# A router's experts chosen from shifted logits, its bias as a matmul row, and the second inversion one tile later

### What does this kernel compute?

```python
h = layernorm(word_emb[ids] + pos_emb + type_emb[types]) * gamma + beta   # 2048 tokens, D = 192
h = h + attention(layernorm(h)) @ w_proj + b_proj                        # 16 sequences of 128, 12 heads
x = layernorm(h)
pc = softmax(x @ Wsc + bsc); pmax_c = max(pc); route_c = argmax(pc)      # 4 common experts
dropped = rank of the token in its expert, by falling pmax_c, >= 512     # capacity N / 4
common = ffn[route_c](x) * pmax_c / pmax_c
pu = softmax(x @ Wsu + bsu); pmax_u, route_u likewise                    # 4 unique experts
unique = ffn[route_u](x) * pmax_u / pmax_u
h = h + common + dropped * unique       # ffn: gelu(x @ W1 + b1) @ W2 + b2, width 768
```

### What does the change do?

- The router's bias is a row of the weights against a row of ones in the transposed tokens, and no DVE addition follows. The router's matmuls write to another bank and stand elsewhere in PE's order, and the semaphores between them and their neighbours are others.
- The choice of expert is made from the shifted logits (those that are 0), without the softmax; the softmax's sums and reciprocals follow while PE counts.
- Tiles of each expert are counted by comparisons with multiples of 128, in place of adding, casting and shifting; the slot is summed straight to integers, and compared as integers. In the first pass every token is valid, so `valid`, `tokv` and `scv` are left out of it, and one of the two products of one-hots is made by POOL. The experts' numbers of the tiles are worked out behind the one-hots. `idx_in` is read from the bank of the inversion itself.
- The second inversion and what follows it stand at tile 12, and the numbers of the 15 unique tiles are looked up three at a time in tiles 14 to 18 by PE, ACT and DVE.
- The constant tables are made at the start by POOL and not behind the attention stage; two are new.

The old bodies that stand in the kernel above are left out of the diff.

```diff
+            for table, pattern, base, each in ((iota_s, [[1, P]], 0, 0), (iota_t, [[1, TC]], 0, 0),
+                                               (token1, [[P, NT]], 1, 1), (iota_m, [[1, STEPS]], 1, 0),
+                                               (ranked, [[-1, E]], E, 0), (iota_r, [[P, NT]], 0, 0)):
+                pool.iota(table[:, :], pattern=pattern, base=base, channel_multiplier=each,
+                          allow_small_or_imprecise_dtypes=True).then_inc(s_const, 1)
...
+            pool.wait_ge(s_pperm_in, 1)
+            pool.tensor_tensor(oh_m[:, :, 1, 0:TC], oh_t[:, :, 0:TC],
+                               scale_c.unsqueeze(2).broadcast_to([P, NT, TC]), ALU.mult).then_inc(s_pperm, 1)
...
-            act_e.wait_ge(s_r, 3)
+            act_e.wait_ge(s_shifted, 1)
             act_e.activation(ex[:, :, :], lg[:, :, :], ACT.Exp).then_inc(s_ex, 1)
...
                 if within(n, NT):
-                    dve.wait_ge(s_VY, n + 6)
+                    dve.wait_ge(s_R, n + 1)
                     dve.tensor_copy(wide(logits[:, ds(n, 1), :]),
-                                    bank[:, V_BANK, QC:QC + 2 * E]).then_inc(s_lg, 1)
...
-            dve.wait_ge(s_lg, NT)
-            dve.wait_ge(s_biases, 16 * 3)
             by_router = logits[:, :, :].rearrange("p i (r e) -> p (i r) e", r=2)
             spread = lambda t, n: t.unsqueeze(2).broadcast_to([P, n, E])
...
+            in_order = lambda t, n: t.unsqueeze(1).broadcast_to([P, n, E])
             common = pmax[:, :].rearrange("p (i r) -> p i r", r=2)[:, :, 0]
...
+            oh_r = oh[:, :, :].rearrange("p (i r) e -> p i r e", r=2)
+            scale_r = scale[:, :].rearrange("p (i r) -> p i r", r=2)
+            chosen_c = chosen[:, :, :].rearrange("p (i r) e -> p i r e", r=2)[:, :, 0, :]
+            first_c = first[:, :].rearrange("p (i r) -> p i r", r=2)[:, :, 0]
+
+            own(dve.memset(ohx[:, NT, :], 0.0),
                 dve.memset(passed[:, 0, :, STEPS], 0.0),
                 dve.memset(ends[:, :, 0:E], 0.0))
             dve.wait_ge(s_const, N_CONST)
...
+            dve.wait_ge(s_lg, NT)
+            own(dve.tensor_reduce(top[:, :], by_router, AX, ALU.max))
+            dve.tensor_tensor(lg[:, :, :], by_router, spread(top[:, :], R2), ALU.subtract).then_inc(s_shifted, 1)
+            dve.wait_ge(s_shifted, 1)
+            own(stt(out=chosen[:, :, :], in0=lg[:, :, :], scalar=0.0, in1=in_order(ranked[:, :], R2),
+                    op0=ALU.is_ge, op1=ALU.mult))
+            own(dve.tensor_reduce(first[:, :], chosen[:, :, :], AX, ALU.max))
+            dve.tensor_tensor(ohx[:, 0:NT, :], chosen_c, spread(first_c, NT), ALU.is_equal).then_inc(s_ohx, 1)
+
+            own(dve.tensor_tensor(oh[:, :, :], chosen[:, :, :], spread(first[:, :], R2), ALU.is_equal))
+            dve.wait_ge(s_ex, 1)
+            own(dve.tensor_reduce(den[:, :], ex[:, :, :], AX, ALU.add),
+                dve.tensor_reduce(ex_max[:, :], ex[:, :, :], AX, ALU.max))
+
+            def probabilities_1():
+
+                own(dve.reciprocal(rec[:, :], den[:, :]))
+
+            def probabilities_2():
+
+                own(dve.tensor_tensor(pmax[:, :], ex_max[:, :], rec[:, :], ALU.mult))
+                own(dve.reciprocal(pm_rec[:, :], pmax[:, :]))
+
+            def probabilities_3():
+
+                own(dve.tensor_tensor(scale[:, :], pmax[:, :], pm_rec[:, :], ALU.mult))
+
...
+            def route_kept():
+
+                dve.wait_ge(s_ohx, 2)
                 own(dve.tensor_reduce(valid[:, :], ohx[:, 0:NT, :], AX, ALU.add))
                 own(dve.tensor_tensor(tokv[:, :], token1[:, :], valid[:, :], ALU.mult),
-                    dve.tensor_tensor(scv[:, :], scale_r[:, :, u], valid[:, :], ALU.mult))
+                    dve.tensor_tensor(scv[:, :], scale_r[:, :, 1], valid[:, :], ALU.mult))
+
+            pre = bank[:, 7, 0:NT * E].rearrange("p (i e) -> p i e", e=E)
+
+            def route_ranks(u):
+
                 dve.wait_ge(s_pre, u + 1)
...
+                own(dve.tensor_tensor(pos3[:, :, :], pre, ohx[:, 0:NT, :], ALU.mult),
+                    dve.tensor_tensor(held[:, :, :], bank[:, 7, NT * E:(NT + 1) * E].unsqueeze(2).broadcast_to([P, E, NT]),
+                                      iota_r[:, :].unsqueeze(1).broadcast_to([P, E, NT]), ALU.is_gt))
+                with nc.allow_low_precision(reason="sums of one whole number and zeros"):
+                    own(dve.tensor_reduce(ends[:, 0, E:], held[:, :, :], AX, ALU.add),
+                        dve.tensor_reduce(slot_i[:, 0, :], pos3[:, :, :], AX, ALU.add))
+                own(dve.tensor_tensor(ends[:, 1, E:], ends[:, 0, E:], ends[:, 0, E - 1:2 * E - 1], ALU.add),
+                    dve.tensor_scalar(slot_lo[:, :], slot_i[:, 0, :], P - 1, None, ALU.bitwise_and))
+
+            def route_tiles(u):
+
                 own(dve.tensor_tensor(ends[:, 2, E:], ends[:, 1, E:], ends[:, 1, E - 2:2 * E - 2], ALU.add))
-
-                pre = bank[:, 7, 0:NT * E].rearrange("p (i e) -> p i e", e=E)
+                own(stt(out=pos2[:, :, :], in0=in_order(ends[:, 2, E - 1:2 * E - 1], NT),
+                        scalar=float(P), in1=pre, op0=ALU.mult, op1=ALU.add))
+                own(dve.tensor_tensor(pos3[:, :, :], pos2[:, :, :], ohx[:, 0:NT, :], ALU.mult))
+                with nc.allow_low_precision(reason="sums of one whole number and zeros"):
+                    own(dve.tensor_reduce(slot_i[:, 1, :], pos3[:, :, :], AX, ALU.add))
+                own(dve.tensor_scalar(slot_hi[:, :], slot_i[:, 1, :], 7, None, ALU.logical_shift_right))
+
+            def route_experts(u):
+
+                n_t, t0 = (TC, 0) if u == 0 else (TU, TC)
                 own(dve.tensor_tensor(ge[:, 0:n_t, :], iota_t[:, 0:n_t].unsqueeze(2).broadcast_to([P, n_t, E - 1]),
...
+                                      ends[:, 2, E:2 * E - 1].unsqueeze(1).broadcast_to([P, n_t, E - 1]), ALU.is_ge))
+                own(dve.tensor_reduce(tile_e[:, 0:n_t], ge[:, 0:n_t, :], AX, ALU.add))
+                own(dve.tensor_scalar(experts[0:1, t0:t0 + n_t], tile_e[0:1, 0:n_t], float(E * u), None, ALU.add))
+
+            def one_hot_hi(u):
 
                 n_t = TC if u == 0 else TU
...
+                ins = dve.tensor_tensor(oh_t[:, :, 0:n_t], slot_hi[:, :].unsqueeze(2).broadcast_to([P, NT, n_t]),
+                                        iota_t[:, 0:n_t].unsqueeze(1).broadcast_to([P, NT, n_t]), ALU.is_equal)
+                if u == 0:
+                    ins.then_inc(s_pperm_in, 1)
+                    dve.wait_ge(s_pperm_in, 1)
+                else:
+                    own(ins)
+
+            def one_hot_lo():
+
+                return dve.tensor_tensor(oh_s[:, :, :], slot_lo[:, :].unsqueeze(2).broadcast_to([P, NT, P]),
+                                         iota_s[:, :].unsqueeze(1).broadcast_to([P, NT, P]), ALU.is_equal)
+
+            def one_hot_of(a, value, n_t):
+
+                return dve.tensor_tensor(oh_m[:, :, a, 0:n_t], oh_t[:, :, 0:n_t],
+                                         value.unsqueeze(2).broadcast_to([P, NT, n_t]), ALU.mult)
 
             def route_out(u):
 
                 n_t, t0 = (TC, 0) if u == 0 else (TU, TC)
                 dve.wait_ge(s_inv, u + 1)
+                dve.tensor_scalar(idx_in[:, t0:t0 + n_t], bank[:, 7, 256:256 + n_t], -1.0, 0.0, ALU.add,
+                                  ALU.max).then_inc(s_route, 1)
                 own(dve.tensor_copy(inv[:, :, 0:n_t],
                                     bank[:, 7, 256:256 + 2 * n_t].rearrange("p (a t) -> p a t", a=2)))
-                dve.tensor_scalar(idx_in[:, t0:t0 + n_t], inv[:, 0, 0:n_t], -1.0, 0.0, ALU.add,
-                                  ALU.max).then_inc(s_route, 1)
                 own(dve.tensor_scalar(empty[:, 0:n_t], inv[:, 0, 0:n_t], 0.0, float(2 * N), ALU.is_equal, ALU.mult),
                     dve.tensor_copy(slot_scale[:, t0:t0 + n_t], inv[:, 1, 0:n_t]))
                 own(stt(out=out_f[:, 0:n_t], in0=inv[:, 0, 0:n_t], scalar=-1.0, in1=empty[:, 0:n_t],
                         op0=ALU.add, op1=ALU.add))
                 dve.tensor_copy(idx_out[:, t0:t0 + n_t], out_f[:, 0:n_t]).then_inc(s_route_out, 1)
 
-            route_in(0)
+            probabilities_1()
+            probabilities_2()
+            route_ranks(0)
             route_tiles(0)
-            route_one_hots(0)
+            probabilities_3()
+            one_hot_hi(0)
+            one_hot_of(0, token1[:, :], TC)
+            one_hot_lo().then_inc(s_perm, 1)
+            route_experts(0)
             route_out(0)
 
...
             for t in range(TT + 2):
-                if t == TC - 1:
+                if TC - 5 <= t < TC:
                     dve.wait_ge(s_route, 2)
-                    lookup(mybir.EngineType.DVE, found, TC, TU)
+                    lookup(mybir.EngineType.DVE, found, TC + 3 * (t - TC + 5), 3)
                 if 0 <= t - 2:
                     rows_out(t - 2)
                 if t + 1 < TT:
...
                 if t == LEVELS:
```

(139 more changed lines are left out.)

### What does the profiler show before the change?

One profiled execution on the slowest core, in us unless ns is written; L12 is line 12 of the kernel. 1 busy time (PEld: TensorE's weight loads), 2 busy tenths in 40 slices (PEclk: granted clock), 3 DMA queues, 4 the chain that ended last, 5 costly groups with the idle time before them and its releaser, 6 DMA issues.

```text
span 342.0 us, 9947 instructions
## 1 busy us (share of the span) xinstructions
PE 271.5 (79%) x3518; PEld 250.7 (73%) x3518; DVE 217.7 (64%) x631; ACT 191.2 (56%) x584; POOL 194.3 (57%) x208
## 2 busy tenths in 40 slices
PE   0027889899999999976206999996998999999950
PEld 0026678788888888854105999996997999999940
DVE  1458789898989896553674777788665444334410
ACT  1313889788798988871202544543675555545410
POOL 5599554868667665237007266657566666764340
PEclk9999899999999999997555999998999999999995
DMA  5806100614142231312703033333562225431000
GB/s 100 329 26 226 33 15 22 201 41 127 47 125 50 89 95 33 100 51 61 292 0 92 18 57 52 57 56 58 129 148 51 41 45 62 59 57 18 2 1 0
DMA packets 18432, 26.21 MB, mean 77 GB/s; under 512 B 6704, under 2 KB 14608, under 8 KB 18384
## 3 DMA queue, kind: packets, MB, share of 16 engines
q1 hardware_dynamic: 11088, 17.29, 16.1%
q0 software_dynamic: 7296, 8.28, 13.8%
HBM read 19.65 MB, written 7.01 MB: 78 GB/s over the span
## 4 chain that ended last, share of the span: by engine, by line
PE 56%; POOL 11%; DVE 10%; ACT 8%; issue 7%; DMA 5%; DVEq 0%; SPq 0%; POOLq 0%; ACTq 0%
PE bank L1016 21%; PE bank L1253 19%; ACT probs L494 6%; PE bank L1039 3%; POOL xn L381 3%; PE bank L1010 3%; PE bank L1057 3%; DMA h<-in_word,ids_sb 3%; POOL h L356 2%; PE bank L1011 2%; POOL rstd L373 2%; POOL xn L390 2%; DVE negmax L760 1%; DVE stage L895 1%; DVE t_lo L701 1%
## 5 line engine op out<-in xcount | busy, mean ns | idle before, releaser
L443 POOL DMA_INDIRECT out<-y,idx_out x34 | 55.8, 1640 | 53.3 <-DVE y L970 51.4
L1253 PE MATMUL bank<-e,stage 128*128 x408 | 73.8, 331 | 0.8 <-DVE yb L966 0.8
L581 ACT ACTIVATE stage<-bank,b_sb 128x128 f32<-128x128 f32 x204 | 57.1, 367 | 27.4 <-PE bank L1016 27.3
L1253 PEld LDWEIGHTS bank<-e,stage 128*128 128x128 f32 x408 | 65.5, 190 | 1.0 <-issue 1.0
L1016 PE MATMUL bank<-xg_hi,w 128*128 128x128 f16 x612 | 63.8, 225 | 0.0
L1016 PE MATMUL bank<-xg_lo,w 128*128 128x128 f16 x408 | 61.6, 225 | 0.0
L494 ACT ACTIVATE probs<-bank,negmax 128x128 f32<-128x128 f32 x192 | 53.5, 412 | 6.5 <-DVE negmax L760 6.5
L1016 PEld LDWEIGHTS bank<-xg_hi,w 128*128 128x128 f16 x612 | 54.0, 101 | 0.4
L431 POOL DMA_INDIRECT xg<-xrows,idx_in x34 | 35.9, 1056 | 26.9 <-DVE idx_in L908 16.8
L966 DVE TENSOR_TENSOR yb<-bank,b_sb 128x192 f32<-128x192 f32 x34 | 12.2, 358 | 54.3 <-PE bank L1253 49.6
L561 ACT ACTIVATE xg_hi<-bank 128x256 f16<-128x256 f32 x34 | 13.1, 384 | 56.3 <-PE bank L1011 56.3
(11 more groups left out here) (201 smaller groups left out, 659.5 us busy)
## 6 DMA issues: line engine op xcount, KB each, us to landing
w_f<-in_wexp SPq DMA_DIRECT2D x8, 768.0 KB, 6.6
e<-in_wexp SPq DMA_DIRECT2D x8, 576.0 KB, 4.1
out<-h SPq DMA_DIRECT2D x16, 96.0 KB, 1.7
xrows<-xn SPq DMA_DIRECT2D x16, 96.0 KB, 1.7
stage<-in_wqkvp SPq DMA_DIRECT2D x2, 576.0 KB, 8.0
b_sb<-in_b SPq DMA_DIRECT2D x1, 768.0 KB, 4.3
xg<-xrows,idx_in POOLq DMA_INDIRECT x34, 2.9
out<-y,idx_out POOLq DMA_INDIRECT x34, 3.6
```

The source lines that it names most:

```text
L443: pool.indirect_dma_start(out=out, out_offset=bass.IndirectOffsetOnAxis(ap=idx_out[:, o:o + 1], axis=0), in_=y[:, o % YB, :], in_offset=No ...
L581: ins = act_e.activation(act[:, par, f * P:(f + 1) * P], bank[:, 2 * par + half, (f % 3) * P:(f % 3 + 1) * P], ACT.Gelu, bias=b1_sb[:, ds( ...
L1253: ins = pe.matmul(to, act[:, 1 - par, c * P:(c + 1) * P], wide(e_2[:, ds(found[o], 1), c * D:(c + 1) * D]), start=(c == 0), stop=(c == FC ...
```

### What were the times without the change?

| | |
|---|---|
| median of 3 executions | 343.99 us (341.45 to 344.08) |
| the profiled execution | 343.93 us, span 342.0 us |
| PE busy | 271.5 us, 79% of the span |
| DVE, ACT, POOL busy | 217.7, 191.2, 194.3 us |
| mean granted TensorE clock | 0.932 |
| chain that ended last | PE 56%, POOL 11%, DVE 10%, ACT 8%, issue 7%, DMA 5% |

### Did it help?

The kernel now needs 5.7% more time.

The changed kernel took 362.85 us (361.72 to 363.79, four executions) where the kernel before took 343.67 us: the ratio is 1.0571, with a 95% interval of 1.051 to 1.0631. It is 5.7% slower, where 2% faster was forecast. The profiled execution took 361.72 us with a span of 360.0 us; the mean granted clock is 0.911 in place of 0.932.

The account below looks back on a forecast made before the run. PE was taken to bound the expert stage; gains of 4.1 us in routing, 2.1 us at the second inversion and 0.9 us at the look-up sum to 7.1 us, from 344.0 to 336.9 us, between 333.8 and 340.3 us.

Parts of the forecast that it names:

- the same work moves to another place: Attention stage: the work was taken as unchanged there, and nothing was counted for it.
- the strongest way to the other side: Router's new hand-overs: next transpose waits until DVE reads the logits, costing PE 0.5 us in each of 16 steps, ending at 345 us.
- Routing: DVE's chain from bias addition to idx_in: about 9.8 us instead of 14.0 us, bringing gather and first tile forward 4.1 us.
- The choice without the softmax: Start of the routing chain: four wide and one small step up to the one-hot choice, 1.5 us instead of 4.8 us.
- the long one-hot comparison: Routing's one-hots on DVE: the comparison stays 2.28 us while POOL makes one product of 0.47 us beside it.
- The second inversion and the look-up: Unique tiles: 2.1 us counted for the inversion a tile later, 0.9 us for looking up 15 numbers in threes.
- PE's wait of 2.7 us: PE's wait at the second inversion; moving it a tile later leaves 0.6 us, so 2.1 us was counted.

### Why was the prediction wrong?

**The cause of the outcome.** The change put the router's logits into the bank into which PE transposes the next tokens, and made that transpose wait until DVE had copied the logits. DVE makes this copy at the start of a step, and in its timeline the instructions start one after another in the program's order. Just ahead of the copy stand two maxima over the scores (0.56 and 0.55 us) and the low parts of the rows (0.68 us), and the first maximum needs scores that PE issues behind the router. So PE waited 1.88 us in each step, ten times between 60 and 165 us, 18.8 us in all. The granted clock then fell from 1.00 to between 0.82 and 0.88 in seven of ten steps, which made PE's 7.4 us of work up to 1.4 us longer. The last logits came 27.6 us later. With DVE's copy alone moved ahead of those three instructions, and every wait of PE kept, the kernel took 335.88 us in place of 362.85 us.

**The step that failed.** The forecast said of the attention stage that the same work moves to another place, and counted nothing. It did name the new wait of the transpose as the strongest way to the other side, at 0.5 us in each of 16 steps and 345 us in all, and left 0.03 for any time slower by over 1%. The mechanism of this wait was right and its size was wrong: 1.88 us a step, and behind it the clock. The 0.5 us were not worked out from DVE's order of instructions, which the program showed: the price of this wait is the time of all that stands ahead of the short copy in DVE's order. These are two maxima, the low parts and a small instruction, and from the start of the first (99.75 us) to the end of the copy (101.50 us) they took 1.75 us. The forecast also had no term for the granted clock of these steps, which was 1.00 before.

**Routing, right in mechanism, 4.1 us forecast and 3.4 us measured.** From the last logits to the end of the gather's indices the time fell from 14.0 to 10.6 us. The choice without the softmax came in 1.5 us as forecast. The error is mainly the long one-hot comparison, taken as unchanged at 2.28 us; with a product of POOL beside it, it took 2.79 us, and without, in the second pass, 2.28 us. No run took the product away alone.

**The second inversion and the look-up, undersized: 3.0 us forecast, 4.6 us measured.** The starts of ACT's copies of the transposed rows give the tiles' pace, 3.9 us a tile at this point. Around the second inversion one pair of copies stood 8.3 us apart before; after, two pairs stand 5.0 and 4.3 us apart, which is 1.5 us lost in place of 4.4 us. At the look-up of 15 numbers one pair stood 5.6 us apart; in threes none of them stands more than 3.91 us apart behind the inversion. The forecast took PE's wait of 2.7 us for the whole price of the stall before. But the granted clock fell behind that wait to 0.60, so that the next 30 matmuls took 2.81 us in place of 1.68 us; with the shorter waits of the change it stayed at 1.00. The clock, for which the forecast had no term, thus made this gain larger as it made the loss in the attention stage larger. So the stalls gave 2.9 us and 1.7 us; the look-ups in threes left no gap at all, where 0.6 us was forecast to stay. The whole stretch from the indices to the end is 6.2 us shorter; 1.4 us of that lie in the first four tiles, which took 13.6 us in place of 14.9 us at a granted clock of 0.85 in place of 0.76. With the router put back they took 14.7 us at 0.78, so that part does not come from the new routing or the later inversion.

**What would have come out without the router's move.** With the router put back and all the rest of the change kept, the kernel took 334.29 us, 0.9741 of the kernel before. The forecast of 336.9 us was a fair forecast of that kernel, and not of the one with the move; it was helped by two errors of opposite sign, 0.7 us too much for the routing and 1.6 us too little for the unique tiles. The move alone, in the kernel before, cost 28.1 us.

**Why the wait could not simply go.** The Trainium skill, "PSUM — Partial Sum Buffer", section "PSUM bank collisions raise a hardware error", says that PE may not write to a bank while DVE reads the same partitions of it, other columns included, and that the hardware does not make one wait for the other. No run here shows it: no run let PE write to the shared bank without this wait.

### What carries over to other kernels?

When a new wait makes a busy engine wait for a short instruction of another, read what stands ahead of that instruction in its own queue, and whether that in turn needs the waiting engine's latest work; the instruction's own 0.13 us says nothing of the price. A buffer or bank that changes its neighbours is a change of the schedule even where the work stays the same. Price a repeated stall of PE with the clock: here matmuls at the lower clock added 8.9 us to 16.9 us of idle time.

### What did the runs show of the hardware?

An idle time of 1.88 us (1.58 us in the last) in each of ten steps of 9.0 to 10.7 us, with PE busy for the rest, was followed by a fall of the granted clock to 0.82 to 0.88 of full speed in seven of ten steps, that is to the lower of the two levels (1.2 in place of 2.4 GHz) for a part of the step; in the other three it stayed at 0.99 or 1.00 behind the same idle time, and why these three differ is open. A single wait of 2.65 us at the second inversion of the kernel before was followed by 30 matmuls at a granted clock of 0.60, while behind the single gap of 1.51 us at its look-up it stayed at 1.00 (264.85 to 269.15 us). With useless transposes in place of the idle time of each step the clock stayed at 1.00 from 60 to 170 us, in the one execution of that kernel. With the useless work the kernel was 5.8 us faster than the median without it.
